# Heads of the attention cores written out, and one matmul for the experts' last 48 up and gate columns

### What is the reference?

```python
# first layer's attention (the second has an ALiBi bias in the scores and no latent)
B, S, H, Dh = 2, 2048, 16, 16
scores = jnp.einsum('bihd,bjhd->bhij', q, k) * SCALE
attn = jax.nn.softmax(scores, axis=-1)
out = jnp.einsum('bhij,bjhd->bihd', attn, v)
...
# first layer's experts: E = 8, K = 2 of them per token, F = 816, D = 256
def step(acc, p):
    uw, ub, gw, gb, dw, db, w = p
    h = jax.nn.silu((xf @ gw.T + gb) * (xf @ uw.T + ub))
    return (acc + w[:, None] * (h @ dw.T + db), None)
```

### What does the change do?

In both attention cores every head is written out, so the loop and its jumps are gone from each engine. In the experts, the last 48 columns of up and gate lie side by side in the weight table: gate in columns 0 to 47, up in 64 to 111, for each half. One matmul of 112 columns per half computes both, with gate on partitions 0 to 47 of the result and up on 64 to 111. ScalarE then reads gate from partitions 0 to 47 and writes to 64 to 111, and the product, the silu and the last down matmul work on partitions 64 and up (the row of ones for down's bias moves from 48 to 112).

```diff
-        LOOPS = (heads - 4) // 4
-        assert LOOPS * 4 == heads - 4
-
         def every_head(eng, step):
 
-            step(Head(0, 0), 3)
-            with eng.Fori(0, LOOPS) as i:
-                for u in range(1, 5):
-                    step(Head(i, u), 3)
-            for c in range(heads - 3, heads):
-                step(Head(0, c), heads - 1 - c)
+            for c in range(heads):
+                step(Head(0, c), min(3, heads - 1 - c))
...
+FULL = (FT - 1) * 128
+RAISED = 64
+JOINT = RAISED + FREST
+UP, GATE, BOTH = 0, HALVES * FULL, 2 * HALVES * FULL
...
-        PARTS = [(m, 128 if m < FT - 1 else FREST) for m in range(FT)]
+        PARTS = [(0, 128) if m < FT - 1 else (RAISED, FREST) for m in range(FT)]
...
-                    for m, size in PARTS:
-                        k = size if m < FT - 1 else size + 1
-                        mm = nc.tensor.matmul(ps_y[b.slot][:, j, :], hid[b.slot][0:k, m, j * 128:(j + 1) * 128],
-                                              wts[b.slot][0:k, DOWN + m * DIM:DOWN + (m + 1) * DIM],
+                    for m, (at, size) in enumerate(PARTS):
+                        k = slice(at, at + size if m < FT - 1 else at + size + 1)
+                        mm = nc.tensor.matmul(ps_y[b.slot][:, j, :], hid[b.slot][k, m, j * 128:(j + 1) * 128],
+                                              wts[b.slot][k, DOWN + m * DIM:DOWN + (m + 1) * DIM],
                                               start=m == 0, stop=m == FT - 1)
...
-                    for x, at in ((0, UP), (1, GATE)):
+                    for x, at, width in ((0, UP, 128), (1, GATE, 128)) if m < FT - 1 else ((0, BOTH, JOINT),):
                         for k in range(HALVES):
-                            c = at + k * FFN + m * 128
-                            mm = nc.tensor.matmul(ps_h[bank(b, m)][0:size, x, :], wts[s][:, c:c + size],
+                            c = at + k * (FULL if m < FT - 1 else JOINT) + (m * 128 if m < FT - 1 else 0)
+                            mm = nc.tensor.matmul(ps_h[bank(b, m)][0:width, x, :], wts[s][:, c:c + width],
                                                   rows_t[s][:, k, :], start=k == 0, stop=k == HALVES - 1)
...
-                    nc.scalar.activation(gated[bank(b, m)][0:size, :], ps_h[bank(b, m)][0:size, 1, :], ACT.Identity,
+                    nc.scalar.activation(gated[bank(b, m)][at:at + size, :], ps_h[bank(b, m)][0:size, int(m < FT - 1), :], ACT.Identity,
                                          bias=wts[b.slot][0:size, GATEB + m:GATEB + m + 1]).then_inc(gate_out, 1)
...
-                    nc.vector.scalar_tensor_tensor(prod[bank(b, m)][0:size, :], ps_h[bank(b, m)][0:size, 0, :],
-                                                   wts[b.slot][0:size, UPB + m:UPB + m + 1], gated[bank(b, m)][0:size, :],
+                    rows_of = slice(at, at + size)
+                    nc.vector.scalar_tensor_tensor(prod[bank(b, m)][rows_of, :], ps_h[bank(b, m)][rows_of, 0, :],
+                                                   wts[b.slot][rows_of, UPB + m:UPB + m + 1], gated[bank(b, m)][rows_of, :],
                                                    ALU.add, ALU.mult).then_inc(prod_out, 1)
```

More of the change, by code:

```diff
@@ L44 @@
 SUBS = BLOCK // 128
-UP, GATE, DOWN, UPB, GATEB = 0, 2 * FFN, 4 * FFN, 4 * FFN + FT * DIM, 4 * FFN + FT * DIM + FT
+FULL = (FT - 1) * 128
+RAISED = 64
+JOINT = RAISED + FREST
+UP, GATE, BOTH = 0, HALVES * FULL, 2 * HALVES * FULL
+DOWN = BOTH + HALVES * JOINT
+UPB, GATEB = DOWN + FT * DIM, DOWN + FT * DIM + FT
 EROW = GATEB + FT
@@ L1475, in step @@
                 pe.wait_ge(copied, b.n + 2)
-                for m, size in PARTS:
+                for m in range(FT):
                     if m == DOWN_AT:
@@ L1504, in silu @@
             def silu(b, m):
-                size = PARTS[m][1]
+                at, size = PARTS[m]
                 act.wait_ge(prod_out, b.n * FT + m + 1 + R)
@@ L1508, in silu @@
                     act.wait_ge(down_done, b.n + 1)
-                nc.scalar.activation(hid[b.slot][0:size, m, :], prod[bank(b, m)][0:size, :], ACT.Silu).then_inc(hid_out, 1)
+                nc.scalar.activation(hid[b.slot][at:at + size, m, :], prod[bank(b, m)][at:at + size, :], ACT.Silu).then_inc(hid_out, 1)
             def step(b, last):
                 act.wait_ge(w_in[b.slot], b.fills * 16)
-                for m, size in PARTS:
+                for m, (at, size) in enumerate(PARTS):
                     if m == DOWN_AT and not last:
@@ L1529, in _ @@
             for s in range(R):
-                nc.vector.memset(hid[s][0:64, FT - 1, :], 1.0).then_inc(ones_set, 1)
+                nc.vector.memset(hid[s][64:128, FT - 1, :], 1.0).then_inc(ones_set, 1)
             nc.vector.nop().then_inc(prod_out, R)
@@ L1639, in moe_arrays @@
         w = g(name + "_w").reshape(EXPERTS, FFN, HALVES, 128).transpose(0, 3, 2, 1)
-        out[:, :, at:at + HALVES * FFN] = w.reshape(EXPERTS, 128, HALVES * FFN)
+        out[:, :, at:at + HALVES * FULL] = w[:, :, :, 0:FULL].reshape(EXPERTS, 128, HALVES * FULL)
+        for k in range(HALVES):
+            c = BOTH + k * JOINT + (RAISED if at == UP else 0)
+            out[:, :, c:c + FREST] = w[:, :, k, FULL:FFN]
     down = g("down_w").transpose(0, 2, 1)
     for m in range(FT):
[L1643 to L1647, removed]
+        p, size = (0, 128) if m < FT - 1 else (RAISED, FREST)
+        out[:, p:p + size, DOWN + m * DIM:DOWN + (m + 1) * DIM] = down[:, m * 128:m * 128 + size]
+        out[:, p:p + size, UPB + m] = g("up_b")[:, m * 128:m * 128 + size]
+        out[:, 0:size, GATEB + m] = g("gp_b")[:, m * 128:m * 128 + size]
+    out[:, RAISED + FREST, DOWN + (FT - 1) * DIM:DOWN + FT * DIM] = g("down_b")
     return {"experts": out.reshape(EXPERTS * 128, EROW), "gate_w": C(g("gate_w").T), "gate_b": C(g("gate_b"))}
```

### Where does the old version spend its time?

How to read it: one execution, slowest core, us unless ns; L and a number is a source line. 1 busy time by engine, 2 the same in 40 slices (tenths; PEclk the granted TensorE clock), 3 DMA queues, 4 the chain that set the end, 5 groups by cost and what they waited for, 6 DMA issues and landing times. The chain is left out here.

```text
span 4627.6 us, 105338 instructions
## 1 busy us (share of the span) xinstructions
PE 4137.6 (89%) x34736; PEld 1910.2 (41%) x34736; DVE 3265.1 (71%) x3951; ACT 2665.9 (58%) x5088; POOL 420.4 (9%) x785
## 2 busy tenths in 40 slices
PE   7589999999999967999999265999999999997798
PEld 5223333333333255777777232333333333233565
DVE  6699889889889545212221357989889889892998
ACT  3258888888888811333333021888878888785111
POOL 3000000000000001111111410000000000000000
PEclk9789999999999966999999676999999999998999
DMA  3311111111111022444444232111111111111000
GB/s 103 111 28 40 34 37 41 37 33 41 39 33 39 13 80 102 162 159 154 153 157 159 62 100 75 30 44 40 36 41 42 36 39 43 38 26 52 7 14 16
DMA packets 171907, 288.89 MB, mean 62 GB/s; under 512 B 74451, under 2 KB 127526, under 8 KB 166438
## 3 DMA queue, kind: packets, MB, share of 16 engines
q1 hardware_dynamic: 156950, 156.47, 11.6%
q0 software_dynamic: 14480, 126.16, 7.7%
HBM read 228.49 MB, written 53.22 MB: 61 GB/s over the span
## 5 line engine op out<-in xcount | busy, mean ns | idle before, releaser
L454 DVE TENSOR_REDUCE Bc_tile_max<-Bc_ps_max 128x1 f32<-128x1024 f32 x1024 | 1204.0, 1219 | 166.2 <-PE Bc_ps_max L368 142.0
L454 DVE TENSOR_REDUCE Ac_tile_max<-Ac_ps_max 128x1 f32<-128x1024 f32 x1024 | 1204.0, 1219 | 156.5 <-PE Ac_ps_max L368 132.3
L432 ACT ACTIVATE Bc_probs<-Bc_ps_s 128x512 f32<-128x512 f32 x2048 | 1110.3, 596 | 310.0 <-PE Bc_ps_s L385 262.1
L432 ACT ACTIVATE Ac_probs<-Ac_ps_s 128x512 f32<-128x512 f32 x2048 | 1110.3, 596 | 301.4 <-PE Ac_ps_s L385 252.9
L385 PE MATMUL Ac_ps_s<-Ac_q_rows,Ac_k_rows 99*32 99x512 bf16 x8192 | 634.2, 386 | 6.5 <-ACT Ac_probs L432 6.5
L385 PE MATMUL Bc_ps_s<-Bc_q_rows,Bc_k_rows 105*32 105x512 bf16 x8192 | 634.1, 385 | 6.5 <-ACT Bc_probs L432 6.5
L1546 DVE SCALAR_TENSOR_TENSOR Me_prod<-Me_ps_h,Me_wts,Me_gated 128x256 f32<-128x256 f32 (+1 forms) x273 | 131.7, 483 | 620.4 <-ACT Me_gated L1518 602.7
L396 PE MATMUL Bc_ps_o<-Bc_probs,Bc_v_ones 128*32 128x512 f32 x4096 | 539.9, 602 | 17.9 <-ACT Bc_probs L432 7.7
L396 PE MATMUL Ac_ps_o<-Ac_probs,Ac_v_ones 128*32 128x512 f32 x4096 | 538.4, 601 | 9.1 <-ACT Ac_out_t L438 6.2
L1486 PE MATMUL Me_ps_h<-Me_rows_t,Me_wts 128*128 128x256 f32 (+1 forms) x2184 | 492.8, 383 | 7.6 <-DMA Me_wts<-in_experts,Me_which 7.6
L366 PE MATMUL Ac_ps_max<-Ac_k_rows,Ac_q_rows 48*128 48x512 bf16 x1024 | 410.2, 445 | 70.2 <-DMA Ac_low_half<-A_parts_k 27.0
(11 more groups left out here) (290 smaller groups left out, 3300.2 us busy)
## 6 DMA issues: line engine op xcount, KB each, us to landing
M_slot_out<-Me_outs SPq DMA_DIRECT2D x39, 256.0 KB
Ac_q_rows<-A_parts_q SPq DMA_DIRECT2D x128, 64.0 KB
Ac_k_rows<-A_parts_k SPq DMA_DIRECT2D x64, 128.0 KB
Ac_spread<-A_inv SPq DMA_DIRECT2D x128, 64.0 KB, 1.9
Bc_q_rows<-B_parts_q SPq DMA_DIRECT2D x128, 64.0 KB
Bc_k_rows<-B_parts_k SPq DMA_DIRECT2D x64, 128.0 KB
Bc_spread<-B_inv SPq DMA_DIRECT2D x128, 64.0 KB, 2.0
A_parts_q<-Ap_partsq SPq DMA_DIRECT2D x24, 256.0 KB, 2.4
```

Source lines behind the costliest of these rows:

```text
L432: nc.scalar.activation(probs[n % PROBS][:], ps_s[bank_turn(h, n) % 3][:], ACT.Exp, scale=scale).then_inc(exp_done, 1)
L454: nc.vector.tensor_reduce(tile_max[:, h.slot % 2, n // QB, n % QB // MW:n % QB // MW + 1], ps_max[p % 2][:].rearrange("p a n -> p (a n)"), ...
```

### What were the times without the change?

| | |
|---|---|
| time before, median of 3 | 4628.41 us (4627.96 to 4632.34) |
| profiled execution, its own time | 4629.36 us |
| span of the profile | 4627.6 us |
| TensorE matmul busy | 4137.6 us, 89% of the span |
| VectorE busy | 3265.1 us, 71% |
| ScalarE busy | 2665.9 us, 58% |
| granted TensorE clock, mean | 0.934 of full speed |
| first core's maxima (first to last start) | 218.6 to 1566.7 us |
| experts' up and gate matmuls (first to last start) | 1809.5 to 2569.7 us |

### What was predicted before the run?

TensorE was taken to bound both changed stages, the attention cores and the experts. From 4628 us, 71 us for the jumps and 35 us for the experts' matmuls were subtracted, giving 4522 us, range 4500 to 4570.

### Did it help?

Change in run time: -2.6%.

| | before | after |
|---|---|---|
| median | 4628.18 us (4627.56 to 4632.34, 4 runs) | 4508.47 us (4507.21 to 4511.19, 4 runs) |
| ratio, 95% interval | | 0.974 [0.9723, 0.9757] |
| span of the profile | 4627.6 us | 4506.7 us |
| instructions in the profile | 105338 | 89140 |
| granted TensorE clock, mean | 0.934 | 0.942 |

What follows compares the result with a forecast made beforehand.

Steps and rivals of the forecast that it cites:

- Twelve jumps at 5.9 us make 71 us: Attention cores' loop of four heads: each of twelve jumps back costs about 5.9 us; writing heads out saves 71 us.
- The jump that counts is TensorE's: Attention cores: TensorE bounds them, its matmuls idle on "issue" six times per core, 21.0 and 19.1 us.
- Straight code is supplied without pauses: Written-out heads in the attention cores: expected to run at the pace of heads inside an iteration, without instruction pauses.
- The rival: Written-out heads pause for instructions twice per four heads, 5.9 us each, giving 4664 us; chance of slower 0.04.
- Four records at 0.225 us per block make 35 us: Experts' last 48 columns: two matmuls instead of four, two records each, in 39 blocks at 0.225 us per record: 35 us.
- low end: Range's lower bound, 4500 us: takes 7.2 us per jump in the heads and a little more.
- ScalarE and VectorE keep their times: Experts: instructions with rows moved to partitions 64 to 111 keep the same lengths, and both engines have slack.

### Why was the prediction right in the heads and too low in the experts?

**The main cause.** The kernel went from 4628.18 to 4508.47 us, where 4522 us was forecast with a range of 4500 to 4570, because TensorE bounds both changed stages and lost idle and slow time there. With the heads written out and the experts left as they were, the two attention cores fell from 1354.6 and 1362.4 us to 1322.4 and 1321.4 us, 73.2 us together: TensorE's twelve jumps back in the loop of heads, with a branch of 3.3 to 4.4 us each and a stretch at 1.2 GHz behind it, are gone. The rest, 46.4 us, is the experts' stage, from 768.6 to 722.2 us, in which four of 56 up and gate records per block are gone and with them a stall.

**Twelve jumps at 5.9 us make 71 us: right in sum.** The prediction priced a jump by four heads with a jump against four without, and not only by the waits that the profile names (21.0 and 19.1 us in the two cores). This was what made it right. The named waits, 40.1 us, are little more than half of the 72.8 us that the two cores gained. All of TensorE's listed waits in the two cores, from the first scores on, fell by 41.5 us, from 76.4 to 34.9; the other 31 us, by difference, are slower running, for which the trace shows the granted clock at 1.2 GHz for 6.8 us at each jump; no run had the pauses without the slow clock. With the loop on TensorE alone, jumps with 6.8 us at 1.2 GHz cost 5.2 us and those with 3.4 us cost 3.8 us; the idle time was 0.6 us longer at the former, so about 0.9 of the 1.4 us between them is left for the further 3.4 us at the lower clock. That the sum came within 2 us is partly luck: the 5.9 us was read from one jump of the first core, and the cores gained 5.3 us per jump in the first and 6.8 us in the second.

**The jump that counts is TensorE's: for the most part.** The prediction read the cost from TensorE's waits and gave the other engines none. The loop on TensorE alone cost 57.7 us in the two cores, the loop on the four others 14.6 us. With the loop on the four others, TensorE waits for ScalarE's exponentials by up to 0.9 us at a time, and no clock falls; which of the four is the cause was not tested. The two costs do not simply add within a core.

**Straight code is supplied without pauses: right.** Written out, the heads between the first and the last few take 41.17 to 41.19 us, and one in four about 41.67. Inside a loop's iteration it was 41.26 us. The rival, two pauses per four heads and 4664 us, did not come: TensorE shows no wait on "issue" of its own in the heads after. Nor had the loop saved TensorE any loading: the queue that brings its instructions moved 288 packets with the loop and 239 written out. The idle time at a jump was 3.0 to 3.5 us on average (18.0 / 6 to 20.9 / 6) with the loop on TensorE alone. The Trainium skill, "Advanced Engine Details and Errata", Control Flow Timing, gives about 108 ns for a compare-and-branch; the trace differs for TensorE's jump back in this loop, 3.3 to 4.4 us before, and the measurement decides. A jump need not be that dear: in the experts' loop TensorE's branch took 215 ns in the median.

**Four records at 0.225 us per block make 35 us: too small by 11 us.** This step, the price of the four records that one joint matmul per half saves, failed in its size. The 0.225 us was the mean over all records of the line, wide and narrow, and it took the narrow ones for average. A record costs 0.216 us in a run of equal ones. What is dearer is the change from 128 columns to 48 and back: 327 ns per block over the first two records on either side. Four joint matmuls of 112 columns, as many as before, took 755.9 us: 33.7 us above the new stage, which is 39 x 4 x 0.216, and 12.7 us below the old, next to 39 x 0.327 = 12.8. The gain is 33.7 for records and 12.7 for stalls. The range still held the result, but its low end was meant for dearer jumps, not for this. The Trainium skill, "TensorEngine Tiling (Array Packing)", Key Properties, says that a change of tiling mode drains TensorE. The trace would agree if 48 columns are another mode than 128, which no run here shows: a record of the other width starts 309 ns after its predecessor instead of 216, and 112 columns among 128 add nothing.

**ScalarE and VectorE keep their times: nearly.** For the 48 rows of the last tile, which now cross from partitions 0 to 47 to partitions 64 to 111, ScalarE's bias takes 467 ns after and 469 before, and its silu 413 and 417 ns. VectorE's product takes 491 ns where it took 475, which the prediction did not expect; it costs nothing, as TensorE stays busy 615.00 of 615 us. The down matmuls of a block take 6.79 us both before and after.

**What stays open.** The six jumps of the kernel before cost more in the second core (40.8 us) than in the first (32.0). The trace shows where: in five of the six, TensorE paused again for 1.2 to 2.1 us before the value matmuls, and that pause ended 3.0 to 3.3 us after the first. These waits came to 9.8 us in the second core (7.7 on ScalarE's exponentials, 2.1 on "issue") and to 1.0 us in the first, with all engines in the loop, and to 1.0 to 1.5 us in either core with the loop on TensorE alone or on the others alone. Why it takes all five engines, and only there, is open. So is what TensorE's branch of 3.3 to 4.4 us waits for: 16 KB of instructions are loaded during each, but no run changed that alone.

### What carries over to other kernels?

Price a loop's jump by the difference of iterations with and without it on the bounding engine, not by its idle row, since the slow clock behind the idle time comes on top; and count the jumps of the engines that feed it as well. Before removing a matmul of odd size, look at the starts of its neighbours: the mean of a group hides a stall that sits where the shape changes, and a narrow matmul may be cheaper when it is joined to, or padded towards, the width of those around it. In this kernel the 49-row down matmuls still show it after the change (their two records start 309 and 320 ns after the one before instead of 216, twice per block); padding them was not tried.

### What did the runs show of the hardware beyond expectation?

- A change between matmuls of 128 and of 48 columns and back cost 327 ns, spread over the first two records on either side; a change between 128 and 112 columns cost nothing.
- TensorE's branch back to the start of the loop of heads took 3.3 to 4.4 us with all engines in the loop, with 16 KB of instructions loaded during each; the other engines' branches took 40 to 78 ns.
- An idle time of TensorE at a jump came with 6.8 us at 1.2 GHz with all engines in the loop (2.9 to 4.0 us idle), and with 3.4 or 6.8 us with TensorE alone in it (2.9 to 4.1 us idle); pauses of up to 0.9 us, with the loop on the other engines, came with none.
